# Edge vectors and x fetched in the first stage, weights laid out beside the basis: a graph network on one core

## What was changed

In `stage_tiles`, ScalarE's queue loads all 13 blocks of vectors into one tile `vectors`, and SyncE's queue loads x behind the store of `rel_d`; `stage_load` goes. In `stage_basis` the loads and their waits go; the squares move from VectorE to ScalarE, which does those of the next block between the second and the third of its four Abs and Relu pairs; `raw`, `sq`, `norm` and `hab` get two buffers and the basis three; VectorE's order becomes unit vectors of block k, preparation of block k + 1, products of block k. GpSimd in the same stage loads W2, clears `agg` and lays the weights out in DRAM, and ScalarE and VectorE scale them there. `stage_tensor_product` only loads `wy`.

```diff
--- before.py
+++ after.py
@@ stage_tiles @@
             sp.dma_start(rel_d.rearrange("(k t e) -> t k e", k=K, t=P), dstf[:, :, :]).then_inc(stored, 16)
-            sp.wait_ge(stored, 48)
+            for rows_ in SPREAD:
+                sp.dma_start(x[rows_, :, :], by_node(x_in)[rows_]).then_inc(stored, 16)
+            sp.wait_ge(stored, 80)
+            sp.wait_ge(fetched, 16 * K)
...
         def _(act):
+            for k in range(K):
+                act.dma_start(vectors[:, k, :, :].rearrange("p e w -> p (e w)"),
+                              attr3.rearrange("(k t e) w -> k t (e w)", k=K, t=P)[k]).then_inc(fetched, 16)
@@ stage_basis @@
-    rows = [m.sb(f"ba_rows{b}", [P, P, 3]) for b in range(2)]
     clip = [m.sb(f"ba_clip{b}", [P, 3, P]) for b in range(2)]
-    raw = m.sb("ba_raw", [P, 3, P])
-    sq = m.sb("ba_sq", [P, 3, P])
-    norm = m.sb("ba_norm", [P, P])
-    hab = m.sb("ba_hab", [P, 3, P])
+    raw = [m.sb(f"ba_raw{b}", [P, 3, P]) for b in range(2)]
+    sq = [m.sb(f"ba_sq{b}", [P, 3, P]) for b in range(2)]
+    norm = [m.sb(f"ba_norm{b}", [P, P]) for b in range(2)]
+    hab = [m.sb(f"ba_hab{b}", [P, 3, P]) for b in range(2)]
     hat = [m.sb(f"ba_hat{b}", [P, P, 3, 4]) for b in range(2)]
-    bases = [m.sb(f"ba_basis{b}", [P, P, 20]) for b in range(2)]
+    bases = [m.sb(f"ba_basis{b}", [P, P, 20]) for b in range(3)]
     knot = m.sb("ba_knot", [P, 5])
+    w2s = m.sb("ba_w2s", [HID, 7, P])
+    wsc = m.sb("ba_wsc", [HID, 4, P])
+    zero = m.sb("ba_zero", [C, 6 * P])
     turned = [m.ps(f"ba_turned{b}", [P, 3, P]) for b in range(2)]
...
             pool.memset(knot[:, 4:5], 1.0).then_inc(consts, 1)
+            pool.dma_start(w2s[:, :, :].rearrange("h i u -> h (i u)"), W2).then_inc(w_loaded, 16)
+            pool.memset(zero[:, :], 0.0).then_inc(w_zeroed, 1)
+            pool.wait_ge(w_zeroed, 1)
+            pool.dma_start(wy_d.rearrange("f b h o -> f (b h o)"), zero[:, :]).then_inc(w_laid, 16)
+            pool.dma_start(w2_d[:, 0:7].rearrange("h i u w -> h (i u w)"), W2).then_inc(w_laid, 16)
+            pool.memset(agg[0:C, :], 0.0).then_inc(cleared, 1)
+            pool.wait_ge(w_scaled, 3)
+            pool.dma_start(w2_d[:, 7:10].rearrange("h i u w -> h (i u w)"),
+                           wsc[:, 0:3, :].rearrange("h i u -> h (i u)")).then_inc(w_laid, 16)
+            pool.wait_ge(w_laid, 48)
+            blocks = 0
+            for half in range(2):
+                low, high = slice(16 * half, 16 * half + 8), slice(16 * half + 8, 16 * half + 16)
+                u = slice(8 * half, 8 * half + 8)
+                for rows, part, b in ((low, B_S, 0), (high, A_S, 0), (low, B_G, 1), (high, A_G, 1), (low, SC_E, 2),
+                                      (high, SC_C, 2), (low, SC_V, 3), (high, SC_V, 4), (high, SC_V, 5)):
+                    pool.dma_start(wy_d[rows, b], w2_d[:, part, u, :].rearrange("h u w -> u h w")).then_inc(w_laid, 16)
+                    blocks += 1
+            pool.wait_ge(w_laid, 48 + 16 * blocks)
 
         @block.sync
         def _(sp):
-            def load(k):
-                sp.dma_start(rows[k % 2][:, :, :].rearrange("p e w -> p (e w)"), av[k]).then_inc(loaded[k % 2], 16)
-
-            load(0)
-            load(1)
             for k in range(K):
                 sp.wait_ge(made, k + 1)
-                sp.dma_start(bv[k], bases[k % 2][:, :, :].rearrange("p t w -> p (t w)")).then_inc(stored[k % 2], 16)
-                if k + 2 < K:
-                    sp.wait_ge(turned_ready, k + 1)
-                    load(k + 2)
-            sp.wait_ge(stored[0], 16 * -(-K // 2))
-            sp.wait_ge(stored[1], 16 * (K // 2))
+                sp.dma_start(bv[k], bases[k % 3][:, :, :].rearrange("p t w -> p (t w)")).then_inc(stored[k % 3], 16)
+            for b in range(3):
+                sp.wait_ge(stored[b], 16 * len(range(b, K, 3)))
 
         @block.tensor
         def _(pe):
             for k in range(K):
-                pe.wait_ge(loaded[k % 2], 16 * (k // 2 + 1))
                 if k >= 2:
-                    pe.wait_ge(scaled, 3 * k - 3)
+                    pe.wait_ge(kept, k - 1)
                 for w in range(3):
-                    ins = pe.transpose(turned[k % 2][:, w, :], rows[k % 2][:, :, w], ident[:, :])
+                    ins = pe.transpose(turned[k % 2][:, w, :], vectors[:, k, :, w], ident[:, :])
                 ins.then_inc(turned_ready, 1)
 
         @block.scalar
         def _(act):
+            def square(k):
+                act.wait_ge(kept, k + 1)
+                if k >= 2:
+                    act.wait_ge(normed, k - 1)
+                act.activation(sq[k % 2][:, :, :], raw[k % 2][:, :, :], ACT.Square).then_inc(squared, 1)
+
             act.wait_ge(consts, 5)
+            square(0)
             for k in range(K):
                 act.wait_ge(normed, k + 1)
-                act.activation(norm[:, :], norm[:, :], ACT.Sqrt).then_inc(rooted, 1)
-                act.wait_ge(clipped, k + 1)
+                act.activation(norm[k % 2][:, :], norm[k % 2][:, :], ACT.Sqrt).then_inc(rooted, 1)
+                act.wait_ge(capped, k + 1)
                 if k >= 2:
                     act.wait_ge(made, k - 1)
                 for n in range(4):
-
-                    if n or k:
-                        act.wait_ge(hatted, 4 * k + n)
-                    act.activation(hab[:, :, :], clip[k % 2][:, :, :], ACT.Abs, bias=knot[:, n:n + 1])\
+                    if n == 2 and k + 1 < K:
+                        square(k + 1)
+                    if 4 * k + n >= 2:
+                        act.wait_ge(hatted, 4 * k + n - 1)
+                    act.activation(hab[n % 2][:, :, :], clip[k % 2][:, :, :], ACT.Abs, bias=knot[:, n:n + 1])\
                        .then_inc(away, 1)
                     act.wait_ge(away, 4 * k + n + 1)
-                    act.activation(hat[k % 2][:, :, :, n].rearrange("p t w -> p w t"), hab[:, :, :], ACT.Relu,
+                    act.activation(hat[k % 2][:, :, :, n].rearrange("p t w -> p w t"), hab[n % 2][:, :, :], ACT.Relu,
                                    bias=knot[:, 4:5], scale=-1.0).then_inc(hatted, 1)
+                if k == 0:
+                    act.wait_ge(w_loaded, 16)
+                    act.activation(wsc[:, 0, :], w2s[:, WC, :], ACT.Copy, scale=PW_V).then_inc(w_scaled, 1)
+                    act.activation(wsc[:, 1, :], w2s[:, WE, :], ACT.Copy, scale=PW_V * 1.5 ** 0.5).then_inc(w_scaled, 1)
 
         @block.vector
         def _(dve):
             def products(k):
                 dve.wait_ge(hatted, 4 * k + 4)
-                if k >= 2:
-                    dve.wait_ge(stored[k % 2], 16 * (k // 2))
+                if k >= 3:
+                    dve.wait_ge(stored[k % 3], 16 * (k // 3))
                 h = hat[k % 2]
-                dve.tensor_copy(bases[k % 2][:, :, 0:4], h[:, :, 0, :])
+                dve.tensor_copy(bases[k % 3][:, :, 0:4], h[:, :, 0, :])
                 for k2 in range(4):
-                    ins = dve.tensor_tensor(bases[k % 2][:, :, 4 + 4 * k2:8 + 4 * k2], h[:, :, 1, :],
+                    ins = dve.tensor_tensor(bases[k % 3][:, :, 4 + 4 * k2:8 + 4 * k2], h[:, :, 1, :],
                                             h[:, :, 2, k2:k2 + 1].broadcast_to([P, P, 4]), ALU.mult)
                 ins.then_inc(made, 1)
 
-            for k in range(K):
+            def prepare(k):
+
                 dve.wait_ge(turned_ready, k + 1)
                 if k >= 2:
+                    dve.wait_ge(united, k - 1)
+                    dve.wait_ge(squared, k - 1)
+                dve.tensor_copy(raw[k % 2][:, :, :], turned[k % 2][:, :, :]).then_inc(kept, 1)
+                if k >= 2:
                     dve.wait_ge(hatted, 4 * k - 4)
-                dve.tensor_copy(raw[:, :, :], turned[k % 2][:, :, :]).then_inc(scaled, 1)
-                dve.wait_ge(scaled, 3 * k + 1)
-                dve.tensor_tensor(sq[:, :, :], raw[:, :, :], raw[:, :, :], ALU.mult).then_inc(squared, 1)
+                dve.wait_ge(kept, k + 1)
+                dve.tensor_scalar(clip[k % 2][:, :, :], raw[k % 2][:, :, :], 3.0, 0.0, ALU.mult, ALU.max).then_inc(clipped, 1)
                 dve.wait_ge(squared, k + 1)
-                dve.tensor_reduce(norm[:, :], sq[:, :, :].rearrange("p w t -> p t w"), AX_X, ALU.add).then_inc(normed, 1)
-                dve.tensor_scalar(clip[k % 2][:, :, :], raw[:, :, :], 3.0, 0.0, ALU.mult, ALU.max).then_inc(scaled, 1)
+                dve.tensor_reduce(norm[k % 2][:, :], sq[k % 2][:, :, :].rearrange("p w t -> p t w"), AX_X, ALU.add)\
+                   .then_inc(normed, 1)
+                dve.wait_ge(clipped, k + 1)
+                dve.tensor_scalar(clip[k % 2][:, :, :], clip[k % 2][:, :, :], 3.0, None, ALU.min).then_inc(capped, 1)
+
+            def unit(k):
                 dve.wait_ge(rooted, k + 1)
-                dve.reciprocal(norm[:, :], norm[:, :]).then_inc(inverted, 1)
+                dve.reciprocal(norm[k % 2][:, :], norm[k % 2][:, :]).then_inc(inverted, 1)
```

(119 more changed lines are left out.)

## The computation

```python
n = edge_vec / norm(edge_vec)                       # unit vectors, layer 0: y1 and y2 come from n
h = sqrt(2) * relu(emb @ W1 / sqrt(10))
w = (h @ W2 / 4).reshape(E, 7, 16, 8)               # per-edge weights wa_s, wb_s, wa_g, wb_g, wc, wd, we
s_out, g_out, v_out = products of x[src], x[dst], y1, y2 with w
out0 = segment_sum([tanh(s_out), tanh(g_out) * v_out] * norm, dst)
...
v = edge_attr_3 * 3                                 # layer 3: linear B-spline basis of 4 knots in 3 dimensions
basis = products of (f or 1 - f) over the 3 dimensions at floor(v), floor(v) + 1
```

## Where the time went without the edit

| what | value |
|---|---|
| time, median of 3 runs | 14038.33 us (14035.38 to 14039.08) |
| the profiled execution: time, and its span | 14062.99 us, 14061.3 us |
| first stage ends, basis begins | about 34 us |
| basis begins, x is asked for | 34.15 us, 213.76 us |
| vectors loaded in the basis stage | 13 loads of 192 KB |
| basis stored in the basis stage | 13 stores of 1280 KB |
| in one pass of the basis, VectorE: copy of raw, squares, sum of squares, reciprocal, unit vectors | 0.56, 0.56, 0.59, 0.95, 0.67 us |
| layernorm, from its first instruction to the next stage's first | 224.25 to 248.97 us |
| setup of the tensor product: clearing of `agg` on VectorE | 10.59 us, from 263.02 us |
| the same: issues of the 16 clears of the sums on ScalarE's queue | 16.69 us, from 250.10 us |
| the same: last scaled weights sent to DRAM, first small copy issued | 267.49 us, 272.72 us |
| the same: first gather on GpSimd | 290.96 us |
| mean DMA rate in the first 400 us | 108 GB/s |

### One profiled run, no edit

The page is one execution under the profiler, slowest core; times in us unless marked ns, Lnnn a source line. Parts: engine busy times, 40 slices in busy tenths (PEclk is TensorE's granted clock), DMA queues, the critical chain, the costliest instruction groups (busy, mean ns, idle before and its releaser), DMA issues. The chain is left out here.

```text
span 14061.3 us, 300000 instructions
## 1 busy us (share of the span) xinstructions
PE 10310.1 (73%) x77117; PEld 6168.4 (44%) x77117; DVE 7459.3 (53%) x21255; ACT 8115.5 (58%) x30517; POOL 10130.1 (72%) x9210
## 2 busy tenths in 40 slices
PE   1888888777777777599996666666666666666666
PEld 1444444444444444378884333334333333333333
DVE  4888888855555555455553333334333334333333
ACT  3444444300000000077776888886988886988887
POOL 1666666588888888677775777775777775777775
PEclk5999999877777777689998999998999998999998
DMA  3333333333333333300001111111111111111111
GB/s 113 69 69 69 69 69 69 62 44 43 44 43 43 44 43 44 46 12 13 12 12 21 21 21 21 21 21 21 21 21 21 21 21 21 21 21 21 21 21 21
DMA packets 1019719, 504.23 MB, mean 36 GB/s; under 512 B 692150, under 2 KB 958854, under 8 KB 1017860
## 3 DMA queue, kind: packets, MB, share of 16 engines
q0 software_dynamic: 456320, 150.71, 11.6%
q1 hardware_dynamic: 502370, 222.92, 6.7%
q10 hardware_dynamic: 60960, 129.78, 3.4%
HBM read 426.65 MB, written 75.99 MB: 36 GB/s over the span
## 5 line engine op out<-in xcount | busy, mean ns | idle before, releaser
L724 POOL DMA_INDIRECT got_s<-table,idx_s x4992 | 4771.5, 956 | 1604.1 <-issue 1465.5
L768 ACT ACTIVATE xk_s<-got_s,bas_s 128x32 f32<-128x32 f32 x19968 | 4421.0, 309 | 369.1 <-DMA got_s<-table,idx_s 355.6
L880 PE MATMUL cross_s<-spot_s,xk_s 128*128 128x256 f32 x9984 | 3457.1, 439 | 1526.3 <-ACT xk_s L768 1280.3
L880 PEld LDWEIGHTS cross_s<-spot_s,xk_s 128*128 128x128 f32 x9984 | 1634.1, 202 | 3272.0 <-issue 1721.4
L1580 POOL DMA_INDIRECT sums_d<-sc_acc,sc_row x1456 | 2682.5, 1842 | 464.7 <-issue 462.3
L783 DVE TENSOR_TENSOR agg<-agg,out_s 128x16 f32 x5040 | 828.9, 164 | 3772.0 <-PE out_s L838 3765.9
L1027 POOL DMA_INDIRECT p_got<-table,p_idx x1672 | 1599.8, 957 | 805.6 <-issue 479.6
L817 DVE TENSOR_TENSOR spot_s<-bas_s,place_s 128x256 f32<-128x256 f32 x4992 | 2082.9, 419 | 2.3
L1599 ACT ACTIVATE sc_acc<-sc_shared 128x224 f32<-128x224 f32 x208 | 74.4, 358 | 3047.8 <-PE sc_shared L1744 3047.8
L736 ACT ACTIVATE kept_s<-cross_s 128x512 f32<-128x512 f32 x2496 | 1456.1, 583 | 277.2 <-PE cross_s L880 276.5
L1712 PE MATMUL sc_bank<-sc_wide,sc_owner 128*128 128x512 f32 (+1 forms) x2940 | 1529.2, 683 | 35.6 <-DVEq L1652 34.2
(11 more groups left out here) (295 smaller groups left out, 11145.2 us busy)
## 6 DMA issues: line engine op xcount, KB each, us to landing
p_hid<-hid_d ACTq DMA_DIRECT2D x209, 512.0 KB
sc_line<-srcf_d SPq DMA_DIRECT2D x209, 448.0 KB
got_s<-table,idx_s POOLq DMA_INDIRECT x4992
bas_s<-basis_d SPq DMA_DIRECT2D x624, 80.0 KB
p_win<-table SPq DMA_DIRECT2D x1680, 2.0 KB
p_got<-table,p_idx POOLq DMA_INDIRECT x1672
sc_win<-table SPq DMA_DIRECT2D x1664, 2.0 KB
sums_d<-sc_acc,sc_row POOLq DMA_INDIRECT x1456
```

The lines of the kernel that those rows point to most:

```text
L724: pool.indirect_dma_start(out=got[b][:, j, :], out_offset=None, in_=table[:, :], in_offset=bass.IndirectOffsetOnAxis(ap=idx[b][:, j:j + 1] ...
L768: ins = act.activation(xk[s][:, j, k, :], got[b][:, j, :], ACT.Copy, scale=bas[b][:, j, k:k + 1])
L880: ins = pe.matmul(cross[j // 2][:, :, j % 2, :], xk[s][:, j, :, :].rearrange("p k c -> p (k c)"), spot[s][:, j, :, :].rearrange("p k n -> ...
```

## Expected

The prediction took all of the first 290 us to lie in series, each stage ending at a barrier; 50 + 10 + 18 - 5 = 73 us less gave 13965 us, range 13945 to 13988 us.

## On the chip

Faster: a run takes 0.55% less time than it did.

| | before | after |
|---|---|---|
| time, median of 5 runs each | 14037.6 us (14035.22 to 14039.08) | 13958.54 us (13954.43 to 13966.12) |
| ratio, with its 95% interval | | 0.9945 (0.9931 to 0.9960) |
| source indices landed and converted (start) | 8.98 us | 15.63 us |
| basis begins | 34.15 us | 40.11 us |
| x asked for in a stage of its own | 213.76 us | no such stage |

The kernel became 79.1 us faster, 0.56%. At the last mark of the table the change is 82.3 us ahead, and the instructions that follow are the same in both kernels.

The account below looks back on a forecast made before the run.

Parts of the forecast that it names:

- TensorE's wait of 12.4 us: Basis stage: of each 13.4 us pass TensorE waits 12.4 us for the next vectors; resident vectors remove that wait.
- The basis, forecast 50 us less: Basis stage: about eleven full passes give 46 us less and the shorter head 4 us, 50 us less.
- 9.2 us forecast: Basis stage: one pass in the new order, a loop of ScalarE and VectorE, estimated at 9.2 us.
- GpSimd's work beside the basis, forecast to hide: Basis stage: GpSimd's copies and its clearing of agg should hide in the 125 us of the basis.
- The danger on the other side: Basis: GpSimd's copies over 7 us each hold VectorE, basis outlasts 180 us, time near 14075 us; chance of slower 0.02.
- x, forecast 10 us: Stage that loads x, from 213.8 to 224.3 us: it goes, with its 10 us.
- The setup, forecast 18 us less: Tensor product's setup: weights laid out beforehand leave the zeroing of tables, ending near 271 us: 18 us less.
- The first stage, forecast 5 us more: First stage: 2.5 MB of vectors share the DMA engines with the index loads, 5 us allowed.

## Afterwards

### Why the prediction was right, and where its terms were off

The prediction was 13965 us; 13958.54 us was measured. The main cause of the gain is that the basis no longer waits for its vectors. With the vectors resident and nothing else changed, the passes took 8.78 us in place of 13.36, the basis 126.7 us in place of 179.6, and the kernel 14017.7 us in place of 14062.6. Before, SyncE asked for each block only behind the store of a finished one, in the timeline of before:

```profile
108.01 0.34 SPq L264 DMA_DIRECT2D basis_d<-ba_basis  x1
108.39 0.43 SPq L258 DMA_DIRECT2D ba_rows<-in_edge_attr_dram  x1
...
113.44 0.91 PE L278 MATMUL ba_turned<-ident,ba_rows 128*128 128x128 f32 x3 [12.45 <-DMA ba_rows<-in_edge_attr_dram]
114.39 0.56 DVE L317 COPY ba_raw<-ba_turned 128x384 f32<-128x384 f32 x1 [6.41 <-PE ba_turned L278]
```

TensorE got the block 5.05 us after it was asked for (2.47 us where nothing was ahead, 34.15 to 36.62 us), and VectorE had then stood 6.41 us. The prediction named TensorE's wait of 12.4 us; that is not what it cost, since TensorE has little to do and still stood 7.4 us of a pass in the changed kernel. The cost is the 4.6 us from 13.36 to 8.78. The order of the transfers made it, and not a lack of room: the buffer that the load at 108.39 us filled had been free since TensorE turned its old block at 86.77 us. Whether two buffers and an earlier request would have brought as much as all vectors resident, no run shows.

The account of the 82.3 us at the first inputs of the tensor product:

| part | measured | from |
|---|---|---|
| vectors resident: the basis from 179.6 to 126.7 us | -52.9 | that part alone |
| new order, squares on ScalarE, more buffers | -11.0 | 5.0 of it ahead of the first copy into the basis; 126.7 us, against 115.7 us with the clear of agg put back on VectorE |
| GpSimd's clear of agg holding VectorE | +5.2 | the kernel with that clear on VectorE, against the changed one's 120.9 us |
| x no longer loaded in a stage of its own | -10.5 | 213.76 to 224.25 us before |
| setup of the tensor product, 40.9 to 21.8 us | -19.1 | the weights alone 17.6 of it |
| first stage, 34.15 to 40.11 us | +6.0 | with the vectors' loads issued later it is 6.2 less |

They add to -82.3 us. The basis is taken here to what follows it, the asking for x or the layernorm.

- **The basis, forecast 50 us less: 46 from 11 passes, 4 from the start.** It became 58.7 us less (179.6 to 120.9 us). The 11 passes gave 55.7 (13.34 to 8.28 us on average), the part ahead of the first copy into the basis 2.5, the rest 0.5. The mechanism was right, and the size of a pass was off: 9.2 us forecast, 8.29 us measured. The forecast added full durations and some 0.2 us for hand-overs, but instructions that do not wait for each other start before the last one has ended: the products took 2.75 us to the next instruction (129.74 to 132.49) where 2.9 were put down, reciprocal and unit vectors 1.53 where 1.62 were, the square 0.43 (134.60 to 135.03) where 0.6 were, and the two Abs and Relu pairs with the hand-over behind them 3.00 (135.03 to 138.03) where 3.3 and a hand-over were. With two buffers the second Abs starts at 136.43 us, ahead of the first Relu's end at 136.62.
- **GpSimd's work beside the basis, forecast to hide.** That step failed in part, and its cost was put at nothing. The small copies hid: their 18 issues took 10.84 us from 56.25 us on, and the whole of GpSimd's transfers cost the basis nothing that shows (115.7 us with them, 115.4 without). The clear of `agg` did not hide: it held one VectorE instruction for 8.1 us and made the basis 5.2 us longer (115.7 us with the clear on VectorE, 120.9 with it on GpSimd). Without it the basis would have beaten the forecast by 14 us and not by 9. That the two misses, a pass priced too high and a stall not priced, have opposite signs is luck. On the whole time moving the clear to GpSimd still lost little, 2.7 us at the first inputs, as on VectorE it holds the setup.
- **The danger on the other side** was that GpSimd's copies take over 7 us each and hold VectorE up, with a basis above 180 us and a time near 14075 us. The copies took 0.60 us each to issue, and what held VectorE were GpSimd's memsets alone. The 14075 us have no sum behind them: with the basis at its old length the other terms give 14038 + 5 - 10 - 18 = 14015 us.
- **x, forecast 10 us.** It was 10.5 us.
- **The setup, forecast 18 us less.** It was 19.1 us; the forecast's own figures, 289.9 and 271 us, make 19. With the weights laid out in the setup again, and `agg` on VectorE in both kernels, it took 41.5 us against 23.9: the chain of the weights, with ScalarE's 16 clears ahead of it and the way through DRAM behind, was what it waited for, and not the clear of `agg` on VectorE.
- **The first stage, forecast 5 us more.** It was 6.0 us. With the vectors' loads issued only once the source indices had landed, the indices were converted at 9.30 us in place of 15.63 us and the basis began at 33.91 us. So the loads of one queue do put off those of the other (from 6 to 10 us the DMA engines moved 289 to 291 GB/s before, with one queue, and 301 to 344 after, with two), and this cost could be avoided by order alone.

The four sizes that were off (8.7, 0.5 and 1.1 us more gained, 1.0 us more lost) are why the marks came to 82.3 us and not to 73. The timed 79.1 us lie between; the spread of the changed kernel's runs alone is 11.7 us.

The Trainium skill's page "SBUF — State Buffer", section "SBUF: two separate sides", says that VectorE and GpSimd share a pair of SBUF ports under an exclusive lock, which a VectorE instruction in a two-port mode needs for its whole length. This case's traces agree: the float32 tensor_scalar from SBUF to SBUF stood 8.48 and 8.47 us beside the clear and ended 0.22 us after it, and took 0.36 us without; in which mode it ran, no trace shows. VectorE's reciprocal, tensor_tensor and copy from PSUM ran beside the same clear in 0.93, 0.68 and 0.53 us, as in other passes. The same page of the Trainium skill warns, in the same section, that a transfer issued by GpSimd is held while VectorE has that lock. No run here shows harm from it: the basis with and without GpSimd's 22 transfers took 115.7 and 115.4 us.

### What to carry to other kernels

A load that is issued behind a store in one engine's order waits for all that makes the store. Where the memory is there, fetch the whole input a stage ahead, but issue it behind the loads that this earlier stage itself waits for. Price a wait by the pass without it and not by the idle time of the engine that waits: 12.4 us of TensorE's idle time were 4.6 us of the pass. Work moved to an idle engine can still hold the busy one: here one long GpSimd memset beside VectorE's float32 tensor_scalar from SBUF to SBUF cost 5.2 us, while 22 small transfers cost nothing measurable. In a stage whose setup has several chains, read the second longest before forecasting what the removal of the longest brings: here it left 22 of 41 us.

### What the runs showed of the hardware

- A float32 tensor_scalar of 0.36 us on VectorE stood 8.48 us, until 0.22 us after GpSimd's memset of 32x12640 elements had ended, and the three VectorE instructions ahead of it (reciprocal, tensor_tensor, copy from PSUM), beside the same memset, took their usual time. Short memsets do it too: the first tensor_scalar of the basis took 0.84 us in the changed kernel beside a memset of 0.77 us on GpSimd, again ending 0.22 us after it, and 0.36 us in the kernel that has no such memset.
- 2.5 MB of loads on ScalarE's queue, begun in the same microsecond as the index loads of SyncE's queue, put off the second of these by 6.6 us (8.98 to 15.63 us), the first by 1.1 us (6.05 to 7.13 us).
